# Attention with rounded weights: keys and queries normalised on VectorE over four heads at once

## The diff under test

In `query_norm` and `key_norm` of VectorE, four operations (subtract the mean and multiply by the reciprocal deviation, both as one scalar per row, one operation per head, from PSUM to SBUF) become two over all four heads: a subtraction from PSUM to SBUF with the means broadcast along each head, and a multiplication in place in SBUF with the reciprocal deviations broadcast in the same way. `o.step` puts a semaphore between the two, since the second reads what the first writes. ScalarE's `query_norm` for the odd groups stays as it is.

```diff
                 def query_norm(t):
                     dve.wait_ge(q_rstd, t + 1)
                     wait(dve, q_turned, t - 1)
-                    for j in range(4):
-                        last = nc.vector.tensor_scalar(qn[:, t % 2, j, :], bank(2 * t + 1)[:, j, :],
-                                                       qmv[:, t % 2, j, 0:1], qrstd[:, t % 2, j:j + 1],
-                                                       ALU.subtract, ALU.mult)
-                    last.then_inc(q_normed, 1)
+                    heads = lambda t: t.unsqueeze(2).to_broadcast([P, 4, HD])
+                    o.step(nc.vector.tensor_tensor(qn[:, t % 2, :, :], bank(2 * t + 1)[:, :, :],
+                                                   heads(qmv[:, t % 2, :, 0]), ALU.subtract))
+                    nc.vector.tensor_tensor(qn[:, t % 2, :, :], qn[:, t % 2, :, :], heads(qrstd[:, t % 2, :]), ALU.mult)\
+                        .then_inc(q_normed, 1)
...
                 def key_norm(t):
                     m = t // 2
                     dve.wait_ge(k_rstd, m + 1)
                     wait(dve, k_turned, m - 1)
-                    for j in range(4):
-                        last = nc.vector.tensor_scalar(kn[:, m % 2, j, :], bank(2 * t)[:, j, :],
-                                                       kmv[:, m % 2, j, 0:1], krstd[:, m % 2, j:j + 1],
-                                                       ALU.subtract, ALU.mult)
-                    last.then_inc(k_normed, 1)
+                    heads = lambda t: t.unsqueeze(2).to_broadcast([P, 4, HD])
+                    o.step(nc.vector.tensor_tensor(kn[:, m % 2, :, :], bank(2 * t)[:, :, :],
+                                                   heads(kmv[:, m % 2, :, 0]), ALU.subtract))
+                    nc.vector.tensor_tensor(kn[:, m % 2, :, :], kn[:, m % 2, :, :], heads(krstd[:, m % 2, :]), ALU.mult)\
+                        .then_inc(k_normed, 1)
```

## The computation

```python
def _ln(x, w, b):
    mu = jnp.mean(x, axis=-1, keepdims=True)
    var = jnp.mean(jnp.square(x - mu), axis=-1, keepdims=True)
    return (x - mu) * jax.lax.rsqrt(var + EPS) * w + b
...
q = _fp8_linear_pertensor(ln_out, wq, wq_scale, q_in_scale).reshape(b, s, g, hpg, d)
q = _ln(q, qln_w, qln_b)
k = _fp8_linear_pertensor(ln_out, wk, wk_scale, k_in_scale).reshape(b, s, g, d)
k = _ln(k, kln_w, kln_b)
v = _fp8_linear_pertensor(ln_out, wv, wv_scale, v_in_scale).reshape(b, s, g, d)
core = _gqa(q, k, v).reshape(b, s, nh * d)
...
cat = jnp.concatenate([core, xout], axis=-1)
catq = _div_clamp_fp8(cat, proj_smooth)
return jnp.einsum('bsi,oi->bso', catq, wproj) * (proj_in_scale * proj_w_scale)
```

## The kernel as it stood

| | |
|---|---|
| time, median of 3 executions | 1776.14 us (1775.8 to 1783.87) |
| profiled execution: its time, its span | 1788.09 us, 1786.2 us |
| mean granted TensorE clock | 0.938 |
| busy: PE (TensorE matmul) | 1523.7 us, 85% |
| busy: PEld (TensorE weight load) | 1129.1 us, 63% |
| busy: DVE (VectorE) | 1301.3 us, 73% |
| busy: ACT (ScalarE) | 855.4 us, 48% |
| busy: POOL (GpSimd) | 608.6 us, 34% |

### One profiled run, no edit

How to read it: one execution, slowest core, us unless ns; L and a number is a source line. 1 busy time by engine, 2 the same in 40 slices (tenths; PEclk the granted TensorE clock), 3 DMA queues, 4 the chain that set the end, 5 groups by cost and what they waited for, 6 DMA issues and landing times. The chain is left out here.

```text
span 1786.2 us, 29112 instructions
## 1 busy us (share of the span) xinstructions
PE 1523.7 (85%) x9092; PEld 1129.1 (63%) x9134; DVE 1301.3 (73%) x3620; ACT 855.4 (48%) x2491; POOL 608.6 (34%) x734
## 2 busy tenths in 40 slices
PE   4999899895548888888888799999887999799994
PEld 3454344563225766666676588888775776788883
DVE  6779697698977989898988346675555444378877
ACT  3265485573555667666776133333331222345552
POOL 1100000575637788877875310111123001321000
PEclk9899999698678999999999799999998999899997
DMA  4356100200939200000000600000046332523200
GB/s 165 101 159 208 70 0 1 88 2 7 190 90 358 83 1 1 1 2 1 1 1 1 208 17 2 29 13 13 13 162 164 101 107 79 205 95 110 77 27 13
DMA packets 103399, 132.49 MB, mean 74 GB/s; under 512 B 13968, under 2 KB 88944, under 8 KB 99280
## 3 DMA queue, kind: packets, MB, share of 16 engines
q1 hardware_dynamic: 87488, 106.23, 18.9%
q0 software_dynamic: 8992, 18.23, 4.1%
q10 hardware_dynamic: 6768, 6.16, 1.0%
HBM read 85.75 MB, written 46.94 MB: 74 GB/s over the span
## 5 line engine op out<-in xcount | busy, mean ns | idle before, releaser
L299 POOL TENSOR_TENSOR g_next_rstd<-g_next_ve,g_minus_half 128x1 f32<-128x1 f32 (+3 forms) x14 | 10.7, 764 | 382.1 <-DVE g_next_ve L289 364.3
L2493 PE MATMUL l2fa_psQ<-l2fa_xT,l2f_home 128*128 128x128 f32 x1024 | 123.9, 281 | 6.2 <-DMA l2f_home<-in_L2f_kvT 6.2
L2493 PEld LDWEIGHTS l2fa_psQ<-l2fa_xT,l2f_home 128*128 128x128 f32 x1024 | 120.7, 197 | 8.5 <-DMA l2f_home<-in_L2f_kvT 6.6
L2999 ACT ACTIVATE l2x_probs<-l2x_psS,l2x_nmax 128x128 f32<-128x128 f32 x256 | 90.9, 375 | 14.4 <-DVE l2x_nmax L2918 14.3
L3282 POOL TENSOR_TENSOR route_rrms<-route_vrms,g_minus_half 128x1 f32<-128x1 f32 x8 | 5.6, 706 | 253.3 <-DVE route_vrms L3304 253.3
L2830 POOL TENSOR_TENSOR l2x_vsm<-l2x_vraw,l2x_smooth_row 128x512 f32<-128x512 f32 x64 | 91.7, 1433 | 0.0
L2821 POOL TENSOR_TENSOR l2x_probs<-l2x_probs,l2x_rtotal 128x512 f32<-128x512 f32 x64 | 66.6, 1041 | 70.3 <-DVE l2x_rtotal L2924 70.2
L3862 POOL DMA_INDIRECT routed_rows<-rows,route_slot_of x32 | 31.9, 997 | 147.1 <-DMA rows<-moe_yg 135.2
L1626 ACT ACTIVATE l2fa_probs<-l2fa_psS,l2fa_bias 128x128 f32<-128x128 f32 x128 | 45.3, 366 | 76.4 <-DVE l2fa_bias L1610 76.4
L3141 PEld LDWEIGHTS l2x_psS<-l2x_kT,l2x_qT 128*128 128x128 f32 x512 | 65.7, 191 | 23.8 <-issue 22.4
L1085 POOL TENSOR_TENSOR l1a_probs<-l1a_probs,l1a_rtotal 128x512 f32<-128x512 f32 x64 | 65.3, 1042 | 32.3 <-DVE l1a_rtotal L1123 32.3
(11 more groups left out here) (551 smaller groups left out, 4621.2 us busy)
## 6 DMA issues: line engine op xcount, KB each, us to landing
rows<-g_row SPq DMA_DIRECT2D x1, 18304.0 KB, 59.8
kT_ctx<-l0f_late SPq DMA_DIRECT2D x32, 256.0 KB, 2.4
v_ctx<-l0f_late SPq DMA_DIRECT2D x32, 256.0 KB, 2.4
l3a_kT<-kT_ctx SPq DMA_DIRECT2D x8, 1024.0 KB, 4.8
l3a_v<-v_ctx SPq DMA_DIRECT2D x8, 1024.0 KB, 4.9
l0f_wrow<-in_L_ffn_w SPq DMA_DIRECT2D x12, 512.0 KB, 4.2
moe_xg<-rows SPq DMA_DIRECT2D x47, 128.0 KB, 2.0
rows<-moe_yg ACTq DMA_DIRECT2D x47, 128.0 KB, 1.7
```

The lines of the kernel that those rows point to most:

```text
L2493: last = nc.tensor.matmul(psQ[bank][:, j, :], w[:, c, h * HD:(h + 1) * HD], xT[u][:, c, :], start=(c == 0), stop=(c == KC - 1))
L2999: last = nc.scalar.activation(probs[:, n % 2, j, :], psS[:, j, :], ACT.Exp, bias=nmax[:, n % 2, j:j + 1], scale=1.0, accum_out=total[:, n ...
```

## Timing with the edit

Run time went up by 1.1%.

The kernel became slower: 1796.77 us (median; 1793.9 to 1799.26) against 1776.63 us for the kernel before, a ratio of 1.0109 with a 95% interval of 1.0087 to 1.0131.

The account below looks back on a forecast made before the run. VectorE, slightly ahead of TensorE, was taken to bound the attention's stretch; 64 norms at plus 0.05 us add about 3 us, 2 to 3 us of it on the path, giving 1778.5 us, range 1773 to 1788.

Parts of the forecast that it names:

- VectorE, slightly ahead of TensorE, bounds this stretch: In the attention's stretch from 600 us, VectorE is busy 384.98 of 435 us and TensorE 380.27; they share the bound.
- The subtraction from PSUM takes 688 ns: First new operation of each of 64 norms, 512 f32 elements with one operand from PSUM: 688 ns on VectorE.
- The sequence alone is 0.05 us longer than the 1.36 us of four operations: Each VectorE norm: 0.688 + 0.03 (semaphore) + 0.692 = 1.41 us against 1.36; times 64, about 3 us more.
- Part of VectorE's delay is absorbed by waits: VectorE idles 50 us of the attention's stretch, so of about 3 us only 2 to 3 us reach the path.
- The product in SBUF takes 692 ns: Second new operation of each norm, 512 elements in place in SBUF with a broadcast factor: 692 ns on VectorE.
- The way to the other side: 64 new SBUF products each hold GpSimd 0.26 us, adding 17 us there; half on the path gives about 1787 us; slower 0.20.

## Review

### Why the prediction was wrong

Forecast was no change within 0.5%, 1778.5 us in a range of 1773 to 1788; measured was 1796.77 us, 1.09% slower (0.87% to 1.31%).

**The main cause.** The second operation of the new norm, a product with its operands in SBUF, and GpSimd's operations of 512 elements on SBUF shut each other out. With GpSimd idle the product takes 0.69 us. Beside GpSimd's division of the weights it took 1.04 to 1.06 us (30 of 32 key norms), beside GpSimd's scaling of the next input 1.67 us (6 of 32 query norms). On the mean these are 1034 ns and 896 ns, 17.4 us more in 64 norms than at 692 ns, on the engine that sets the pace. When the same two operations kept their data in PSUM, and GpSimd was held behind the one other operation that it would have blocked, the attention's stretch was 452.8 us long in place of 468.6 (449.0 before the change), and the kernel took 1780.18 us beside 1776.70 of the kernel before.

The Trainium skill, "SBUF — State Buffer", section "Who interferes with whom", states that a VectorE instruction with two SBUF inputs contends with a GpSimd instruction that reads SBUF; section "SBUF: two separate sides" of the same page has the one that starts first hold the shared ports for the whole instruction, while the other is blocked. This case's traces agree for GpSimd's operations of 512 elements, with 0.69 us alone and 1.04 or 1.67 us beside them, and they show it with a second input of only 4 numbers per row, broadcast along each head. They differ for GpSimd's power of 4 elements per row, about 1.04 us long: a step of VectorE's rounding with two SBUF inputs of 512 elements (cr) lay wholly inside it 35 times in the kernel before and took 0.42 to 0.43 us each time, as it did everywhere; there the measurement decides.

Point by point:

- *VectorE, slightly ahead of TensorE, bounds this stretch*: right as far as VectorE goes. Between 600 and 660 us it was busy 54.18 us after the change, 54.30 before, while TensorE fell from 52.33 to 50.05.
- *The subtraction from PSUM takes 688 ns*: right, 670 and 681 ns.
- *The sequence alone is 0.05 us longer than the 1.36 us of four operations*: right. With the data in PSUM the two took 1.41 us, where the four had taken 1.35 (keys) and 1.36 (queries), and for 64 norms the stretch grew by some 2.3 us beyond what the wait of GpSimd cost.
- *Part of VectorE's delay is absorbed by waits*: not seen with both norms changed, where VectorE's operations grew by about 19 us (20.6 less 1.7 of shorter rounding) and the stretch by 19.6.
- *The product in SBUF takes 692 ns*: the step that failed. The number came from a product of the same shape in a later attention, where GpSimd was nearly idle, and was carried into a stretch where it is busy 79% of the time (344.31 of 435 us). In this neighbourhood the term was 1034 and 896 ns, which makes 17.4 us of the 20.1 by which the kernel became slower. The row was right and the place was wrong: the sum has no term for what GpSimd does beside the product.
- *The way to the other side is that the new products hold GpSimd up by 0.26 us each, half of it on the path, 1787 us*: the contention was seen, but in one direction only and as a slowdown of a quarter of a microsecond. GpSimd was indeed held (its small operation behind the key norm took 0.82 us in place of 0.27), but that hardly reached VectorE, which waited 0.7 us in all for GpSimd's reciprocal deviations; what cost time was the other direction, VectorE held by an operation that had started earlier. And it is no slowdown by a share: the later one waits for the end of the earlier. The timeline of the kernel before already showed this, with the last step of VectorE's rounding (catT) and GpSimd's scaling of the values starting 0.02 us apart, and the scaling, which started second, 0.26 us longer.

The load of GpSimd in the stretch from which the 692 ns came is in one row of the kernel before, busy time of the engine in 1040 to 1200 us, where half of those products lie:

```profile
1040.00:1200.00 160.00, 13.18 (x17) 1.00 0.04 12
```

13.18 of 160 us: a product measured there meets GpSimd rarely. Of all 32 only 7 met it, each time while GpSimd issued a DMA and never at arithmetic, and their lengths were 691 to 695 ns.

**What taking the cause away at one place did.** With the norms' data in PSUM and nothing else, the kernel took 1805.39 us, slower than the change itself. The products were all at 691 ns, but GpSimd, no longer held at the norm, came to its scaling of the values 0.25 us ahead of VectorE's last rounding operation, and that one then waited: 1.39 us in place of 0.42 in 29 of 64 steps (before the change in one), 27.0 us in all, close to what the stretch was longer (27.7 us). One wait of GpSimd that put the two back in order took 23.9 us off the stretch again (452.8 us in place of 476.7; the kernel took 1780.18 us) and cost 1.5 us of it by itself (1779.65 us beside 1776.70, interval of the ratio 0.9998 to 1.0037).

**What stays open.** With the key norms changed alone the products were stretched just as much (1023 ns), yet the stretch grew by 8.1 us where the sum gives 12; 1.7 us of that are two shorter rounding operations, and the cause of the rest stays open. So does the reason why GpSimd's power of 4 elements held nothing.

### What to carry to other kernels

Before a VectorE operation is priced by a row from another stage, look at what GpSimd does beside it: here an operation with both inputs in SBUF, even if one is a small broadcast, waited out what was left of a GpSimd operation of 512 elements (up to 1.67 us in place of 0.69), while those that read their large input from PSUM were not held, neither the four per-head operations (0.395 to 0.411 us, all 128 of the queries) nor the product (0.690 to 0.694 us, all 64). Fewer instructions were no gain, since the fused form (subtract and multiply in one pass, with per-row scalars) became two passes, 1.41 us in place of 1.36. Where VectorE sets the pace and GpSimd has slack, a wait that keeps GpSimd's SBUF work behind VectorE's is nearly free here (1.5 us of stretch), and without it an edit in another operation turned the order and cost 24 us.

### What the runs showed of the hardware that was not expected

The shutting out works between an operation of 512 elements and one of 4: GpSimd's first operation on 4 elements per row (qve) took 0.82 us in place of 0.27 behind a product of VectorE. An operation of VectorE with a single SBUF input held it too: beside the first step of the rounding (cl, 512 elements in bf16) it took 0.42 to 0.49 us in 28 pairs of the kernel before. The one that waits ends less than its own length after the other: the product 0.55 us after GpSimd's end (0.69 alone), catT 0.28 us (0.42 alone), GpSimd's small operation 0.25 us after VectorE's (0.27 alone).

The order of start decides who pays. The Trainium skill, "SBUF — State Buffer", section "Who interferes with whom", says "Issue order, not op shape, decides who blocks." The same pair, catT and the scaling of the values, shows it here: with catT 0.02 us ahead it took 0.42 us and the scaling 1.54; with the scaling 0.25 us ahead it took 1.36 us and catT 1.39. The start that the profile shows is not quite the moment that counts: GpSimd's small operation was the one to wait when it had started 0.07 to 0.10 us ahead of cl, and was not held when it had started 0.13 to 0.15 us ahead.
